# Output projection, second norm, relation features and scores of a two-layer graph network, from three loops into one

## Chip, cores, metric

One core of one Trainium2 chip. The metric is the device time of one execution in microseconds (us), median of several runs.

## The reference

Two graph layers on 6250 nodes with 128 features and 206250 edges in four relations. The part that matters here lies between the two layers. The first layer ends with `out @ Wout + bout`, which is added to `x`. Then comes `h = max(layernorm(x), 0)`, and the second layer needs, for each node and each of the four relations, a feature row and scores:

```python
x_rel = jnp.einsum('ni,rio->rno', x, W).reshape(R, N, H, D)   # R=4, H=4 heads, D=32
cat = jnp.concatenate([src_feat, dst_feat], axis=-1)          # rows of x_rel
alpha = jnp.sum(cat * a, axis=-1)                             # a = attn[edge_types], 2*D long
```

So a node has 4 x 4 source scores and 4 x 4 destination scores, each the sum over 32 features of a feature times an attention number.

## The kernel before

Nodes lie in 49 blocks (`WINDOWS`) of 128, one node per partition. The program is a row of stages, each a block of instruction streams for the five engines, and each stage starts when the one before it is over. In a stage every engine runs a software pipeline: the helper `pipelined` (L47) takes a list of steps, and in round t of an engine's stream step number s works on block t - s, step 0 first. `None` in the list leaves a number unused. Engines meet only through semaphores; each engine's stream is in order. With few blocks per turn the steady part is a hardware loop; if the turn is as long as the count, all is written out.

Before and after the stretch in question stand a sum over edges (`weighted_sums`, TensorE line L1321, VectorE line L1310), and the stage that sends the features to the edges (its first load is L1526). Between them, three stages:

- **Output projection** (L1348 to L1406). For each block ScalarE copies the sums (L1371), TensorE transposes them (L1388), ScalarE copies the result out of PSUM (L1377), TensorE multiplies by `w_out` (L1393) and adds the bias with a matmul of one row (L1394), VectorE adds to `x_sb` (L1404). Buffers are six deep in SBUF and three in PSUM. SyncE loads the two weights at the start.
- **Second norm** (`layernorm_relu_input`, L309 to L331, which the first layer also used). Five wide VectorE instructions over all 49 x 128 numbers of a partition (L318, L320, L321, L322, L325), with small ones between them and one square root on ScalarE (L330).
- **Features and scores** (L1409 to L1492). SyncE first loads the four relation matrices and the attention numbers, spread to all partitions (L1432, L1433). For each block ScalarE applies the Relu (L1441), TensorE transposes (L1463), ScalarE copies (L1447), TensorE multiplies by all four relation matrices at once, 512 columns (L1469), ScalarE keeps the features (L1451), and VectorE forms the scores with two products of 512 numbers (L1484, L1485) and two sums (L1488, L1490).

An fp32 matmul in the source is two matmul instructions and two weight loads on the chip; a transpose is one of each.

Of the kernel before, what the change touches and what calls it, by code (L numbers as in the profile page):

```python
# [77 lines left out]
def gnn_kernel(nc, x, src, dst, edge_attr, edge_type, Wq, Wk, Wv, Wek, Wev, Wexp, Wout, bout, W_rel, attn, out):  # L78
# [1262 lines left out]
    with ExitStack() as sums:  # L1341
# [5 lines left out]
        with ExitStack() as st:  # L1347
            w_out = sb(st, [P, D])  # L1348
            b_out = sb(st, [1, D])
            rows = sb(st, [P, SLOTS, D])  # L1350
            rows_t = sb(st, [P, SLOTS, P])
            ps_t = [ps(st, [P, 512]) for _ in range(BANKS)]
            ps_out = [ps(st, [P, 512]) for _ in range(BANKS)]
            weights = sem("weights")
            copied = sem("copied")
            turned = sem("turned")
            turned_copied = sem("turned_copied")
            projected = sem("projected")
            added = sem("added")
            with nc.Block() as block:  # L1360
# [5 lines left out]

                @block.scalar
                def _(act):
                    def copy_rows(i, slot, turn):
                        wait(act, turned, i - SLOTS + 1)  # L1370
                        nc.scalar.activation(rows[:, slot, :], total[:, bass.ds(i, 1), :].rearrange("p a d -> p (a d)"),  # L1371
                                             ACT.Copy).then_inc(copied, 1)

                    def copy_turned(i, slot, turn):
                        act.wait_ge(turned, i + 1)
                        wait(act, projected, i - SLOTS + 1)
                        nc.scalar.activation(rows_t[:, slot, :], ps_t[slot % BANKS][:, 0:P], ACT.Copy).then_inc(turned_copied, 1)  # L1377

                    pipelined(act, WINDOWS, [copy_rows, copy_turned])

                @block.tensor
                def _(pe):
                    pe.wait_ge(weights, 32)

                    def turn_rows(i, slot, turn):
                        pe.wait_ge(copied, i + 1)
                        wait(pe, turned_copied, i - BANKS + 1)
                        nc.tensor.transpose(ps_t[slot % BANKS][:, 0:P], rows[:, slot, :], ident[:, :]).then_inc(turned, 1)  # L1388

                    def project(i, slot, turn):  # L1390
                        pe.wait_ge(turned_copied, i + 1)
                        wait(pe, added, i - BANKS + 1)
                        nc.tensor.matmul(ps_out[slot % BANKS][:, 0:D], rows_t[:, slot, :], w_out[:, :], start=True, stop=False)  # L1393
                        nc.tensor.matmul(ps_out[slot % BANKS][:, 0:D], ones[0:1, :], b_out[:, :], start=False,  # L1394
                                         stop=True).then_inc(projected, 1)

                    pipelined(pe, WINDOWS, [turn_rows, project])

                @block.vector
                def _(dve):  # L1400
                    def add(i, slot, turn):
                        dve.wait_ge(projected, i + 1)
                        here = x_sb[:, bass.ds(i, 1), :].rearrange("p a d -> p (a d)")
                        nc.vector.tensor_tensor(here, here, ps_out[slot % BANKS][:, 0:D], ALU.add).then_inc(added, 1)  # L1404

                    pipelined(dve, WINDOWS, [add])  # L1406


    with ExitStack() as st:  # L1409
        hn = sb(st, [P, WINDOWS, D])  # L1410
        layernorm_relu_input(hn)
        w_all = sb(st, [P, R, D])
        attn_all = sb(st, [P, R * H1, 2 * HD1])
        h = sb(st, [P, SLOTS, D])
        h_t = sb(st, [P, SLOTS, P])
        product = sb(st, [P, 2, R * H1, HD1])
# [382 lines left out]
```

## Time and profile before

| | us |
|---|---|
| median of 3 runs (9910.06 to 9911.7) | 9911.25 |
| the profiled execution's own time | 9912.99 |
| its span | 9911.3 |
| TensorE busy | 8044.1 |
| VectorE busy | 6935.5 |
| GpSimd busy | 6391.1 |
| ScalarE busy | 3278.0 |

The busy times are sums over the whole program, whose stages are bound by different engines; what one stage costs is read from its own stretch. PE is TensorE's matmuls, PEld its weight loads, DVE VectorE, ACT ScalarE, SP SyncE. PEclk is the granted clock of TensorE, 1.00 for 2.4 GHz and 0.50 for 1.2 GHz.

### The profile page before, as it was taken

To read this page: it belongs to the slowest core of one execution; us is meant where nothing else is said; L and a number is where in the kernel's file an instruction comes from. 1 tells how busy PE (TensorE), PEld (TensorE's weight loads), DVE (VectorE), ACT (ScalarE), POOL (GpSimd) and SP (SyncE) were. 2 spreads that over 40 slices of the span, in tenths; PEclk is the share of its full clock that TensorE was granted. 3 is DMA by queue.
4 is the path that set the end of the run, shared out by engine and by line. 5 is a ranking of instruction groups with operands and counts; after the bars stand their busy time and mean duration, and the time that the engine had idled before them with its cause. 6 is when DMAs were issued, how large, how long until landed. Compare 5 with 4: busy or idle time off the path is not lost. (4 is left out here: it accounts for less than half of the span.)

```text
span 9911.3 us, 254100 instructions
## 1 busy us (share of the span) xinstructions
PE 8044.1 (81%) x66809; PEld 7050.4 (71%) x66810; DVE 6935.5 (70%) x12639; ACT 3278.0 (33%) x10728; POOL 6391.1 (64%) x5980
## 2 busy tenths in 40 slices
PE   6999999999979999999505777988888885883577
PEld 4669999999878888888504663877777775552565
DVE  9989999998845555555497996433333332998899
ACT  0137777777723333333130002222222221222000
POOL 1237777777777777777448990677777777000787
PEclk8889999999989999999758995999999998555899
DMA  6843333333378888888606770222222221442677
GB/s 190 250 122 102 102 103 105 105 105 105 105 194 220 220 219 219 220 220 219 184 15 198 201 193 4 54 58 58 58 58 59 58 58 48 23 23 36 177 189 182
DMA packets 2207406, 1253.61 MB, mean 126 GB/s; under 512 B 1125526, under 2 KB 2014699, under 8 KB 2205904
## 3 DMA queue, kind: packets, MB, share of 16 engines
q1 hardware_dynamic: 1191266, 532.29, 21.0%
q0 software_dynamic: 212416, 558.32, 18.4%
q10 hardware_dynamic: 803630, 161.82, 8.1%
q8 instruction: 49, 0.80, 0.0%
q14 instruction: 45, 0.37, 0.0%
HBM read 745.07 MB, written 510.05 MB: 127 GB/s over the span
## 5 line engine op out<-in xcount | busy, mean ns | idle before, releaser
L1538 POOL DMA_INDIRECT by_dst<-sb x1660 | 1680.9, 1013 | 784.7 <-issue 505.4
L693 POOL DMA_INDIRECT by_src<-sb x1612 | 1608.1, 998 | 552.2 <-issue 469.7
L911 POOL DMA_INDIRECT sb<-kv_table,sb x1660 | 1569.6, 946 | 522.3 <-issue 469.6
L1564 PE MATMUL ps<-sb 128*128 x13280 | 1601.3, 279 | 364.3 <-ACT sb L1586 363.7
L1564 PEld LDWEIGHTS ps<-sb 128*128 128x128 f32 x13280 | 1526.2, 190 | 453.5 <-issue 453.5
L1321 PE MATMUL ps<-sb 128*128 128x128 f32 x7216 | 1026.2, 286 | 564.5 <-DVE sb L1299 270.5
L1321 PEld LDWEIGHTS ps<-sb 128*128 128x128 f32 x7216 | 877.2, 192 | 713.2 <-issue 308.1
L1284 POOL TENSOR_TENSOR sb<-sb 128x512 f32<-128x512 f32 x902 | 1232.9, 1390 | 152.2 <-DMA sb<-by_dst 106.3
L788 PE MATMUL ps<-sb 128*128 128x49 f32 (+1 forms) x6448 | 1264.6, 311 | 0.0
L1299 DVE SCALAR_TENSOR_TENSOR sb<-sb 128x512 f32<-128x512 f32 x902 | 1212.2, 1344 | 0.1
L972 DVE TENSOR_TENSOR sb<-sb,ps 128x1024 f32<-128x1024 f32 x415 | 506.8, 1221 | 998.9 <-DMA sb<-kv_table,sb 982.2
L788 PEld LDWEIGHTS ps<-sb 128*128 128x128 f32 x6448 | 1023.5, 201 | 8.8 <-issue 2.6
L1599 DVE TENSOR_SCALAR sb<-sb 128x512 f32<-128x512 f32 x1660 | 695.0, 482 | 398.7 <-ACT sb L1578 319.5
L1002 PE MATMUL ps<-sb 128*128 128x256 f32 x3320 | 820.6, 390 | 115.0 <-DVE sb L972 109.1
L1002 PEld LDWEIGHTS ps<-sb 128*128 128x128 f32 x3320 | 601.7, 191 | 255.7 <-issue 175.8
L718 ACT ACTIVATE sb<-ps 128x245 f32<-128x245 f32 x1612 | 597.9, 371 | 529.7 <-PE ps L772 470.3
L791 PE MATMUL ps<-sb 128*128 128x49 bf16 (+1 forms) x3224 | 699.4, 217 | 0.0
L1605 DVE TENSOR_SCALAR sb<-sb 128x4 f32<-128x4 f32 x415 | 70.3, 169 | 881.0 <-DMA by_dst<-sb 881.0
L772 PE MATMUL ps<-sb 128*128 128x49 bf16 (+1 forms) x3224 | 633.3, 285 | 18.3 <-issue 15.9
L1099 POOL TENSOR_TENSOR sb<-sb 128x1660 f32<-128x1660 f32 x12 | 59.8, 4980 | 873.0 <-DVE sb L1207 873.0
L1581 ACT ACTIVATE sb<-sb 128x16 f32<-128x16 f32 x415 | 90.4, 218 | 1540.9 <-DMA by_dst<-sb 1540.9
L733 ACT ACTIVATE sb<-sb 128x196 f32<-128x196 f32 x1612 | 571.3, 360 | 0.4 <-DVE sb L826 0.4
(230 smaller groups left out, 16022.2 us busy)
## 6 DMA issues: line engine op xcount, KB each, us to landing
sb<-values SPq DMA_DIRECT2D x451, 256.0 KB, 3.1
sb<-by_dst SPq DMA_DIRECT2D x451, 256.0 KB, 3.5
by_src<-sb POOLq DMA_DIRECT2D x83, 1360.0 KB
sb<-by_src SPq DMA_DIRECT2D x415, 272.0 KB
values<-sb ACTq DMA_DIRECT2D x415, 256.0 KB
sb<-in_edge_attr SPq DMA_DIRECT2D x381, 256.0 KB
sb<-kv_table,sb POOLq DMA_INDIRECT x1660
by_dst<-sb POOLq DMA_INDIRECT x1660
```

Of the source, the lines that this page charges most:

```text
L693: pool.indirect_dma_start(by_src[:, :], bass.IndirectOffsetOnAxis(ap=index[:, slot, j:j + 1], axis=0), rows[:, slot, j, :], None, bounds_c ...
L772: last = nc.tensor.matmul(ps_table[:, keys_of[n]], hot[:, slot, :, n * TILES + j], hot_hi[:, slot, keys_of[n], j], start=False, stop=True, ...
L788: nc.tensor.matmul(found_of(slot, n, j), hot_t[:, slot % BANKS, n, j, :], table[:, slot % BANKS, j, keys_of[n]], start=True, stop=False, s ...
L791: last = nc.tensor.matmul(found_of(slot, n, j), same[:, slot % 2, n, j, :], ones_bf[:, 0:width], start=False, stop=True, skip_group_check= ...
L911: pool.indirect_dma_start(kv[:, slot, j, :], None, kv_table[:, :], bass.IndirectOffsetOnAxis(ap=target[:, slot, j:j + 1], axis=0)).then_in ...
L1002: last = nc.tensor.matmul(ps_kv[:, j, :], edge_t[:, slot % BANKS, j * P:(j + 1) * P], w_e[:, :, :].rearrange("p a d -> p (a d)"), start=Tr ...
L1284: pool.tensor_tensor(by_head, by_head, weight[:, slot, :].rearrange("p (j c) -> p j c", j=TILES)[:, :, 0:heads].unsqueeze(3) .to_broadcast ...
L1299: v.scalar_tensor_tensor(pick[:, slot % PICKS, :, :], weight[:, slot, :].rearrange("p (j c) -> p j c", j=TILES)[:, :, key:key + 1] .to_bro ...
L1321: last = nc.tensor.matmul(ps_sum[slot % BANKS][:, 0:D], pick[:, slot % PICKS, j, :], value[:, slot, j, :], start=(j == 0), stop=(j == TILE ...
L1538: pool.indirect_dma_start(by_dst[:, :], bass.IndirectOffsetOnAxis(ap=index[:, slot, j:j + 1], axis=0), rows[:, slot, j, :], None, bounds_c ...
L1564: last = nc.tensor.matmul(ps_feat[slot % 2][:, j, 0:FEAT], pick[:, slot % 2, t, j * P:(j + 1) * P], features[:, bass.ds(w[j], 1), t, :].re ...
L1599: last = v.tensor_scalar(pick[:, slot % 2, t, :], sources[:, slot % BANKS, :], row1[:, t:t + 1], None, ALU.is_equal)
```

## The change

One stage takes the place of the three. Its loop runs over the 49 blocks, written out. Its steps per engine, in the order of a round, with the block that each works on in round t:

- TensorE: `turn_rows` (t), `project` (t-1), `turn_h` (t-7), `relations` (t-8).
- ScalarE: `copy_rows` (t), `take_root` (t-5), `rectify` (t-6), `keep` (t-8).
- VectorE: `add` (t), `average` (t-1), `centre` (t-2), `spread_of` (t-3), `invert` (t-5), `copy_h` (t-7), `keep_scores` (t-8), and once, in round 4, `score_columns`.

The norm is taken block by block. The scores no longer come from the features: `score_columns` multiplies the relation matrices by the attention numbers once and sums over each head, which gives 32 columns (`w_score`), and `relations` multiplies the normed block by them in a matmul of its own. ScalarE's first copy of the sums (L1371) is gone; TensorE reads them where they lie. All loads stand at the start of the one stage. The transposes have one PSUM buffer each, the products two.

The diff, cut to its core:

```diff
...
+            NEAR, FAR = 4, 10
+            PAIR = 2 * R * H1
...
+            rows_t = sb(st, [P, NEAR, P])
+            centred = sb(st, [P, FAR, D])
...
+            ps_rows = ps(st, [P, 512])
+            ps_out = [ps(st, [P, 512]) for _ in range(2)]
+            ps_h = ps(st, [P, 512])
+            ps_feat = [ps(st, [P, R, D]) for _ in range(2)]
+            ps_score = [ps(st, [P, 512]) for _ in range(2)]
...
             with nc.Block() as block:
...
                 def _(sp):
...
-                    pipelined(act, WINDOWS, [copy_rows, copy_turned])
+                    for r in range(R):
+                        sp.dma_start(w_all[:, r, :], W_rel[r, :, :]).then_inc(relation_weights, 16)
+                    sp.dma_start(attn_all[:, :, :].rearrange("p a b -> p (a b)"),
+                                 attn.rearrange("(o a) b c -> o (a b c)", o=1).to_broadcast([P, R * H1 * 2 * HD1])
+                                 ).then_inc(relation_weights, 16)
                 @block.tensor
                 def _(pe):
                     pe.wait_ge(weights, 32)
                     def turn_rows(i, slot, turn):
-                        pe.wait_ge(copied, i + 1)
-                        wait(pe, turned_copied, i - BANKS + 1)
-                        nc.tensor.transpose(ps_t[slot % BANKS][:, 0:P], rows[:, slot, :], ident[:, :]).then_inc(turned, 1)
+                        wait(pe, rows_copied, i)
+                        nc.tensor.transpose(ps_rows[:, 0:P], total[:, i, :], ident[:, :]).then_inc(rows_turned, 1)
                     def project(i, slot, turn):
-                        pe.wait_ge(turned_copied, i + 1)
...
+                        pe.wait_ge(rows_copied, i + 1)
+                        wait(pe, added, i - 1)
+                        nc.tensor.matmul(ps_out[i % 2][:, 0:D], rows_t[:, i % NEAR, :], w_out[:, :], start=True, stop=False)
+                        nc.tensor.matmul(ps_out[i % 2][:, 0:D], ones[0:1, :], b_out[:, :], start=False,
                                          stop=True).then_inc(projected, 1)
-                    pipelined(pe, WINDOWS, [turn_rows, project])
+                    def turn_h(i, slot, turn):
+                        pe.wait_ge(rectified, i + 1)
+                        wait(pe, h_copied, i)
+                        nc.tensor.transpose(ps_h[:, 0:P], h[:, i % NEAR, :], ident[:, :]).then_inc(h_turned, 1)
+                    def relations(i, slot, turn):
+                        pe.wait_ge(h_copied, i + 1)
+                        if i == 0:
+                            pe.wait_ge(relation_weights, (R + 1) * 16)
+                            pe.wait_ge(score_weights, 2)
+                        wait(pe, kept, i - 1)
+                        wait(pe, scored, i - 1)
+                        nc.tensor.matmul(ps_feat[i % 2][:, :, :].rearrange("p r d -> p (r d)"), h_t[:, i % NEAR, :],
+                                         w_all[:, :, :].rearrange("p r d -> p (r d)"), start=True, stop=True)
+                        nc.tensor.matmul(ps_score[i % 2][:, 0:PAIR], h_t[:, i % NEAR, :], w_score[:, :], start=True,
+                                         stop=True).then_inc(featured, 1)
+                    pipelined(pe, WINDOWS, [turn_rows, project] + [None] * 5 + [turn_h, relations], WINDOWS)
+                @block.scalar
+                def _(act):
+                    a = nc.scalar
+                    act.wait_ge(averaged, 1)
+                    def copy_rows(i, slot, turn):
+                        act.wait_ge(rows_turned, i + 1)
+                        wait(act, projected, i - NEAR + 1)
+                        a.activation(rows_t[:, i % NEAR, :], ps_rows[:, 0:P], ACT.Copy).then_inc(rows_copied, 1)
+                    def take_root(i, slot, turn):
+                        act.wait_ge(squared, i + 1)
+                        a.activation(root[:, i:i + 1], square_sum[:, i:i + 1], ACT.Sqrt, bias=eps[:, 0:1],
+                                     scale=1.0 / D).then_inc(rooted, 1)
+                    def rectify(i, slot, turn):
+                        act.wait_ge(inverted, i + 1)
+                        wait(act, h_turned, i - NEAR + 1)
+                        a.activation(h[:, i % NEAR, :], centred[:, i % FAR, :], ACT.Relu,
+                                     scale=over_root[:, i:i + 1]).then_inc(rectified, 1)
+                    def keep(i, slot, turn):
+                        act.wait_ge(featured, i + 1)
+                        a.activation(features[:, i, :, 0:D], ps_feat[i % 2][:, :, :], ACT.Copy).then_inc(kept, 1)
+                    pipelined(act, WINDOWS, [copy_rows] + [None] * 4 + [take_root, rectify, None, keep], WINDOWS)
                 @block.vector
                 def _(dve):
+                    v = nc.vector
+                    v.memset(eps[:, :], EPS).then_inc(averaged, 1)
                     def add(i, slot, turn):
                         dve.wait_ge(projected, i + 1)
...
-                    pipelined(dve, WINDOWS, [add])
...
-        layernorm_relu_input(hn)
...
-                pipelined(act, WINDOWS, [rectify, copy_turned, keep])
...
-                    wait(pe, turned_copied, i - BANKS + 1)
-                    nc.tensor.transpose(ps_t[slot % BANKS][:, 0:P], h[:, slot, :], ident[:, :]).then_inc(turned, 1)
...
-                    pe.wait_ge(turned_copied, i + 1)
...
-                pipelined(pe, WINDOWS, [turn_h, project])
...
-                    v.tensor_tensor(product[:, 0, :, :], feat, attn_all[:, :, 0:HD1], ALU.mult)
-                    v.tensor_tensor(product[:, 1, :, :], feat, attn_all[:, :, HD1:2 * HD1],
...
-                    v.tensor_reduce(features[:, bass.ds(i, 1), :, D:FEAT].rearrange("p a r h -> p (a r) h"),
...
-                    v.tensor_reduce(dst_score[:, bass.ds(i, 1), :].rearrange("p a c -> p (a c)"),
...
-                pipelined(dve, WINDOWS, [score])
+                        v.scalar_tensor_tensor(x_sb[:, i, :], ps_out[i % 2][:, 0:D], 1.0, x_sb[:, i, :], ALU.mult, ALU.add,
+                                               accum_out=whole_sum[:, i:i + 1]).then_inc(added, 1)
+                    def average(i, slot, turn):
+                        dve.wait_ge(added, i + 1)
+                        v.tensor_scalar(mean[:, i:i + 1], whole_sum[:, i:i + 1], 1.0 / D, None,
+                                        ALU.mult).then_inc(averaged, 1)
+                    def centre(i, slot, turn):
+                        dve.wait_ge(averaged, i + 2)
+                        wait(dve, rectified, i - FAR + 1)
+                        v.tensor_scalar(centred[:, i % FAR, :], x_sb[:, i, :], mean[:, i:i + 1], None,
+                                        ALU.subtract).then_inc(centred_ready, 1)
+                    def spread_of(i, slot, turn):
+                        dve.wait_ge(centred_ready, i + 1)
+                        wait(dve, squared, i - NEAR + 1)
+                        v.scalar_tensor_tensor(square[:, i % NEAR, :], centred[:, i % FAR, :], 1.0, centred[:, i % FAR, :], ALU.mult,
+                                               ALU.mult, accum_out=square_sum[:, i:i + 1]).then_inc(squared, 1)
+                    def invert(i, slot, turn):
+                        dve.wait_ge(rooted, i + 1)
+                        v.reciprocal(over_root[:, i:i + 1], root[:, i:i + 1]).then_inc(inverted, 1)
+                    def copy_h(i, slot, turn):
+                        dve.wait_ge(h_turned, i + 1)
+                        wait(dve, featured, i - NEAR + 1)
+                        v.tensor_copy(h_t[:, i % NEAR, :], ps_h[:, 0:P]).then_inc(h_copied, 1)
+                    def keep_scores(i, slot, turn):
+                        dve.wait_ge(featured, i + 1)
+                        v.tensor_copy(features[:, i, :, D:FEAT],
+                                      ps_score[i % 2][:, 0:R * H1].rearrange("p (r h) -> p r h", h=H1))
+                        v.tensor_copy(dst_score[:, i, :], ps_score[i % 2][:, R * H1:PAIR]).then_inc(scored, 1)
+                    def score_columns(i, slot, turn):
+                        if i == 0:
+                            dve.wait_ge(relation_weights, (R + 1) * 16)
+                            by_head = w_all[:, :, :].rearrange("p r (h d) -> p (r h) d", h=H1)
+                            for k in range(2):
+                                v.tensor_tensor(product[:, k, :, :], by_head, attn_all[:, :, k * HD1:(k + 1) * HD1],
+                                                ALU.mult).then_inc(multiplied, 1)
+                            for k in range(2):
+                                dve.wait_ge(multiplied, k + 1)
+                                v.tensor_reduce(w_score[:, k * R * H1:(k + 1) * R * H1], product[:, k, :, :], AX_X,
+                                                ALU.add).then_inc(score_weights, 1)
+                    pipelined(dve, WINDOWS, [add, average, centre, spread_of, score_columns, invert, None, copy_h,
+                                             keep_scores], WINDOWS)
...
```

## Rows read from the trace of the kernel before

**Rows 1.** Windows: us, PE, PEld, DVE, ACT, POOL busy, PEclk, DMA share, GB/s.

```profile
5951.90:6029.20 77.30, 76.41 (x245) 54.11 (x245) 14.09 (x49) 24.11 (x96) 0.00 (x0) 0.50 0.00 0
6029.20:6064.20 35.00, 0.00 (x0) 0.00 (x0) 34.11 (x8) 1.62 (x2) 0.00 (x0) 0.50 0.00 0
6064.20:6069.80 5.60, 0.00 (x0) 0.00 (x0) 0.00 (x0) 0.51 (x2) 0.00 (x0) 0.50 0.48 142
6069.80:6210.80 141.00, 105.87 (x147) 34.53 (x147) 125.81 (x196) 46.80 (x145) 0.00 (x0) 0.54 0.00 0
6074.00:6082.00 8.00, 4.79 (x12) 1.86 (x11) 7.58 (x13) 3.84 (x12) 0.00 (x0) 0.93 0.00 1
```

**Rows 2.** Timeline where the first loop starts: start, us, engine, line, operation.

```profile
5949.63 0.29 DVE L1310 TENSOR_TENSOR sb<-sb,ps 128x128 f32 x1 [0.61 <-PE ps L1321]
5951.93 0.44 PE L1388 MATMUL ps<-sb 128*128 128x128 f32 x2 [2.45 <-DMA sb<-in_L_gnn_bout]
```

**Rows 3.** Timeline, one block of the output projection.

```profile
5960.29 0.47 PE L1388 MATMUL ps<-sb 128*128 128x128 f32 x1
5960.56 0.63 PE L1393 MATMUL ps<-sb 128*128 128x128 f32 x2
5961.12 0.79 PE L1394 MATMUL ps<-sb 1*128 1x128 f32 x2
5961.85 0.47 PE L1388 MATMUL ps<-sb 128*128 128x128 f32 x1
5961.95 0.29 DVE L1404 TENSOR_TENSOR sb<-sb,ps 128x128 f32<-128x128 f32 x1 [1.27 <-PE ps L1394]
```

**Rows 4.** Timeline around the second norm: the table load, first instruction behind it.

```profile
6029.21 1.28 ACT L330 ACT_TABLE_LOAD   x1 [2.89 <-PEq L1360]
6064.24 0.51 ACT L1441 ACTIVATE sb<-sb 128x128 f32<-128x128 f32 x2 [7.51 <-PEq L305]
```

**Rows 5.** Timeline, one block of features and scores, low clock.

```profile
6191.17 0.69 DVE L1484 TENSOR_TENSOR sb<-ps,sb 128x512 f32<-128x512 f32 x1
6191.28 2.04 PE L1469 MATMUL ps<-sb 128*128 128x512 f32 x2 [0.57 <-DVE sb L1490]
6191.78 0.68 DVE L1485 TENSOR_TENSOR sb<-ps,sb 128x512 f32<-128x512 f32 x1
6193.12 0.42 PE L1463 MATMUL ps<-sb 128*128 128x128 f32 x1
6193.36 0.60 ACT L1451 ACTIVATE sb<-ps 128x512 f32<-128x512 f32 x1 [1.87 <-PE ps L1469]
```

**Rows 6.** Timeline, two sums that VectorE takes along (softmax).

```profile
5074.54 1.89 DVE L1221 SCALAR_TENSOR_TENSOR sb<-sb 128x1660 f32<-128x1660 f32 x1
5076.36 0.08 DVE L1221 DVE_READ_ACCUMULATOR sb<-sb 128x1 f32 x1
5076.48 1.89 DVE L1221 SCALAR_TENSOR_TENSOR sb<-sb 128x1660 f32<-128x1660 f32 x1
```

**Rows 7.** Source views of small VectorE instructions.

```profile
L319 DVE TENSOR_SCALAR sb<-sb x2: 191/191/191, 53.1 to 6036.0; 128x49 f32<-128x49 f32 x2
L324 DVE RECIPROCAL sb<-sb x2: 466/466/466, 73.8 to 6056.8; 128x49 f32<-128x49 f32 x2
```

**Rows 8.** Timeline, handoff from VectorE to TensorE, matmuls at the upper clock.

```profile
5571.59 0.28 DVE L1310 TENSOR_TENSOR sb<-sb,ps 128x128 f32 x1
5571.90 1.15 PE L1321 MATMUL ps<-sb 128*128 128x128 f32 x8 [0.47 <-DVE sb L1310]
```

**Rows 9.** Timeline, one block of features and scores at the upper clock.

```profile
6076.24 1.10 PE L1469 MATMUL ps<-sb 128*128 128x512 f32 x2 [0.21 <-DVE sb L1490]
6077.18 0.27 PE L1463 MATMUL ps<-sb 128*128 128x128 f32 x1
```

**Rows 10.** Timeline, end of the stretch.

```profile
6210.09 0.68 DVE L1490 TENSOR_REDUCE sb<-sb 128x16 f32<-128x512 f32 x1
6212.19 0.94 SPq L1526 DMA_DIRECT2D sb<-scores  x2
```

More of the change, by code:

```diff
@@ L1347, in gnn_kernel @@
         with ExitStack() as st:
+            NEAR, FAR = 4, 10
+            PAIR = 2 * R * H1
             w_out = sb(st, [P, D])
             b_out = sb(st, [1, D])
[L1350 to L1353, printed above, removed]
-            weights = sem("weights")
-            copied = sem("copied")
-            turned = sem("turned")
-            turned_copied = sem("turned_copied")
+            w_all = sb(st, [P, R, D])
+            attn_all = sb(st, [P, R * H1, 2 * HD1])
+            product = sb(st, [P, 2, R * H1, HD1])
+            w_score = sb(st, [P, PAIR])
+            eps = sb(st, [P, 1])
+            whole_sum = sb(st, [P, WINDOWS])
+            mean = sb(st, [P, WINDOWS])
+            square_sum = sb(st, [P, WINDOWS])
+            root = sb(st, [P, WINDOWS])
+            over_root = sb(st, [P, WINDOWS])
+            rows_t = sb(st, [P, NEAR, P])
+            centred = sb(st, [P, FAR, D])
+            square = sb(st, [P, NEAR, D])
+            h = sb(st, [P, NEAR, D])
+            h_t = sb(st, [P, NEAR, P])
+            ps_rows = ps(st, [P, 512])
[3 more added lines that the diff above has]
+            ps_score = [ps(st, [P, 512]) for _ in range(2)]
+            weights = sem("weights")
+            relation_weights = sem("relation_weights")
+            multiplied = sem("multiplied")
+            score_weights = sem("score_weights")
+            rows_turned = sem("rows_turned")
+            rows_copied = sem("rows_copied")
             projected = sem("projected")
             added = sem("added")
+            averaged = sem("averaged")
+            centred_ready = sem("centred_ready")
+            squared = sem("squared")
+            rooted = sem("rooted")
+            inverted = sem("inverted")
+            rectified = sem("rectified")
+            h_turned = sem("h_turned")
+            h_copied = sem("h_copied")
+            featured = sem("featured")
+            kept = sem("kept")
+            scored = sem("scored")
             with nc.Block() as block:
@@ L1365, in _ @@
                     sp.dma_start(b_out[:, :], bout.rearrange("(a d) -> a d", a=1)).then_inc(weights, 16)
[L1367 to L1377, printed above, removed]
-                    pipelined(act, WINDOWS, [copy_rows, copy_turned])
+                    for r in range(R):
[3 more added lines that the diff above has]
+                                 ).then_inc(relation_weights, 16)
                 @block.tensor
```

67 lines of the change are left out of this document (removed).

## The prediction

> **What bounds the kernel now.** I first read the windows of the stretch [rows 1]. GpSimd does nothing in any of them and no transfer runs but the short loads, so this is a closed piece of the program: what the new stage takes longer or shorter, the execution does. The stretch goes from the end of the last addition of the sum, 5949.63 + 0.29 = 5949.92 [rows 2], to the first load of the next stage at 6212.19 [rows 10]: **262.3 us**. It has four parts. The projection loop takes 77.3 us, with PE busy in nearly all of it; the norm 35.0 us, VectorE alone; then 5.6 us in which everything waits for the relation matrices and attention numbers; then 141.0 us of features and scores, where VectorE is busy for 125.8 [rows 1]. The granted clock is 0.50 in the first three and 0.54 in the last, so TensorE is at its lower level (1.2 GHz) nearly throughout, though the stage before ran its matmuls at the upper one [rows 1, 8].
>
> Then the timelines, for the period of a block. In the projection TensorE sets the pace: from one transpose to the next 5961.85 - 5960.29 = 1.56 us [rows 3]. In the last loop VectorE sets it: four instructions of nearly 0.69 us, each starting about 0.61 after the one before where nothing is waited for (6191.17 to 6191.78), besides short waits [rows 5]; 141.0 / 49 = 2.88 us a block.
>
> **What goes.** The norm's 35 us as a stage, the second wait for loads (5.6), two stage changes, VectorE's four wide instructions per block, ScalarE's first copy. By busy time alone that would be a large gain. The question is how the new order of waits ties the engines together.
>
> **The new loop is a ring.** I follow one round t. TensorE issues `turn_rows` (t), `project` (t-1), `turn_h` (t-7), `relations` (t-8), in that order. `turn_h` (t-7) waits until `copy_h` (t-8) is done (one PSUM buffer), and `relations` (t-8) needs the same copy. VectorE makes that copy in its round t-1, behind `add` (t-1), which waits for `project` (t-1): the instruction just ahead of `turn_h` in TensorE's queue. So in each full round TensorE stands while VectorE does `add`, `average`, `centre`, `spread_of`, `invert`, `copy_h`, and VectorE stands while TensorE does `turn_h`, `relations`, `turn_rows`, `project`. The period is the sum, not the larger. ScalarE's instructions lie beside it: `rectify` for a `turn_h` is issued a round earlier, and the copy, root, Relu and copy of a round come to well under 2 us with 0.60 the longest [rows 5]. Only if a round fell to that would they show.
>
> TensorE's part, lower clock. From a transpose to the next matmul 0.27 (5960.29 to 5960.56) [rows 3]. The 512-column pair until the next transpose: 6193.12 - 6191.28 = 1.84 [rows 5]. The score pair with 32 columns is not in the trace. Its streaming is short but it has two weight loads; it can't take less than a transpose with its one load, 0.27, nor more than the bias pair with 128 columns at the same clock, 5961.85 - 5961.12 = 0.73 [rows 3]. I take 0.50, near the other 128-column pair (5960.56 to 5961.12, 0.56). From `turn_rows` to the start of `add`: 5961.95 - 5960.29 = 1.66 [rows 3]. Sum 0.27 + 1.84 + 0.50 + 1.66 = **4.27 us**.
>
> VectorE's part. An instruction's successor starts about 0.08 before its end (0.69 against 0.61) [rows 5]. `add` is 0.29 long [rows 3] and now keeps a sum: that is a second instruction, and the next one starts 5076.48 - 5076.36 = 0.12 after it starts [rows 6]; so 0.21 + 0.12 = 0.33. `spread_of` likewise 0.33. `average` 0.11, by the narrow instruction of 0.191 [rows 7]. `centre` has 128 numbers, between that 0.191 and the 0.29 of the addition: 0.24, so 0.16. `invert` has one number: at least like `average`, 0.11, at most the 0.466 of 49 numbers [rows 7]; I take 0.11. `copy_h` 0.29 to its end, as the addition from PSUM, and 0.03 to TensorE's start (5571.87 to 5571.90) [rows 8]. Sum **1.36 us**; if nothing overlaps, 6 x 0.08 = 0.48 more, and at best, with `centre` as short as `average` and the sums free, 0.29 less.
>
> The page "VectorE: DVE Perf Modes" of the Trainium skill (section on the TRN2 errata) speaks against this cutting up: a fixed cost per instruction, so tiles of 512 or more are advised. By its cycles (120 + 128 from PSUM, 58 + 128 from SBUF) `add` would be about 0.26 us, an estimate from that page, where the row has 0.29; with such lengths the ring would be about 0.1 us shorter and the total some 4 us lower.
>
> **The sum.** A full round is 4.27 + 1.36 = 5.63 us, twice the 2.88 of the old last loop, yet it replaces 1.56 + 0.71 (norm) + 2.88.
> - Start: the first transpose still waits for the first two loads, 5951.93 - 5949.92 = 2.0 us [rows 2]. The other loads took 5.6 us [rows 1] and are wanted in round 4: hidden by the first rounds, at worst 1 us. The one table load, 1.28 [rows 4], finds ScalarE idle at the start.
> - Rounds 0 to 7 at 1.56: 12.5. `score_columns` puts four instructions of 0.61 ahead of VectorE's later additions, partly seen, and the first norm has to run through: together 3.5. So 16.0.
> - Rounds 8 to 48: 41 x 5.63 = 230.8.
> - Round 49 has no transpose of sums: 5.4. Rounds 50 to 56 have no `add` ahead of the copy, so TensorE alone sets them: 7 x (0.27 + 1.84 + 0.50) = 18.3.
> - Tail: the last copy of the features starts 6193.36 - 6193.12 = 0.24 behind the matmul and takes 0.60 [rows 5]; 0.9. Out of the stage: 6212.19 - 6210.77 = 1.4 [rows 10].
>
> Together 2.0 + 16.0 + 230.8 + 5.4 + 18.3 + 0.9 + 1.4 = 274.8 us. The last loop before had a mean clock of 0.54, that is a twelfth of its time at the upper level [rows 1]; the same share of 41 rounds is 3 or 4, each 1.87 shorter (below): 6 us. So **269 us against 262.3, +6.5 us**. The profiled execution would go from 9912.99 to about 9919.5; the median lay 1.7 below it, so 9917.8; I say **9917**. That is no change: a measurement of this kernel tells about 0.2%, 19.8 us.
>
> **Rivals.**
> - The upper clock holds (chance 0.27). TensorE rose twice in the last loop after crowded matmuls, the first time for most of 6074 to 6082 at 0.93, and fell again [rows 1]. At the upper clock: the 512-column pair 6077.18 - 6076.24 = 0.94 [rows 9], a matmul with its load 1.15 / 8 = 0.14 [rows 8], hence the score pair 0.28 and three steps of the projection 0.43, the two transposes 0.2 each and 0.35 to the addition, all estimates from these rows. TensorE 2.40, round 3.76: 1.87 less. Over 41 rounds that is 77, in the seven last 8: 190 us, and with some dozen blocks before it rises about 196, so **9845**. For it: the new bursts of 4.3 us are denser than those before, with 512 columns and 128-column pairs in a row. Against: the projection loop, with PE all but always busy, never left 0.50 [rows 1], and here 1.36 us of standing is added to each round.
> - No ring (0.05): if I have an offset wrong by one and TensorE need not wait, a round is 4.27, 41 x 1.36 = 56 us less: **9862**.
> - Slower (0.14): the ring's handoffs are dearer. Place: VectorE's six instructions each waiting for a semaphore so that none overlaps (+0.48), and the score pair as long as the bias pair (+0.23). At full price 41 x 0.71 + 7 x 0.23 = 31 us above the 269: **9949**. It decides from 13 us above my sum, a round of 5.95 instead of 5.63. For it: several of these instructions have two waits; against: in the last loop VectorE's instructions do overlap [rows 5].
> - The Sqrt among copies could reload ScalarE's table twice a block (2 x 1.28). Behind the norm the first Relu ran with no load [rows 4], so one table serves all; and ScalarE has over 3 us of room in a round of 5.63. Counted under slower.
>
> **How the numbers follow.** Same 0.54 for the forecast; its own range is 9899 to 9931. Faster 0.32: the clock and no ring. Slower 0.14. The range for 8 in 10 reaches down through the clock's case and up past the bounds of the small terms: 9838 to 9937.
>
> **What would show it.** Right: one stage of about 269 us from the last addition to L1526's counterpart; a round near 5.6 us; in it TensorE idle for 1.2 to 1.5 us with `copy_h` as releaser, VectorE idle over 4 us with `project` as releaser; PEclk near 0.5; one table load; all other stages unchanged. Wrong: PEclk well above 0.6 with rounds under 4 us; VectorE's `add` following on without a wait; a score pair above 0.7 or below 0.3.

## The result and the profile after

| us | before | after |
|---|---|---|
| median (5 runs of each in this comparison) | 9911.25 (9910.06 to 9911.7) | 9855.14 (9847.88 to 9863.66) |
| profiled execution, its span | 9912.99, 9911.3 | 9847.88, 9846.3 |
| the stretch from the last addition of the sum to the next stage's first load | 262.3 | 188.4 |
| the last sum over edges, from its first matmul to its last | 661.1 | 670.6 |

The ratio is 0.9944, interval 0.9933 to 0.9956: 0.56% faster, where 9917 and no change were forecast; the range of 9838 to 9937 holds it. The stretch now lasts from 5948.66 to 6137.04, 73.9 us less than in [rows 2, 10]. The span fell by 65.0 only. The first sum (658.5) and all stages between the stretch and the last sum (3016) are as they were; the last sum gave 9.5 us back. The profiled execution after is the fastest of its five, 7 us below their median, so 188.4 is a short value of its stretch.

In the kernel after, TensorE's steps are at L1409 (`turn_rows`), L1414 and L1415 (`project`), L1421 (`turn_h`), L1430 and L1432 (`relations`), VectorE's at L1471 (`add`), L1476, L1482, L1488, L1493, L1498 (`copy_h`), L1502 and L1504. Its stretch in windows, as in [rows 1]:

```profile
5948.70:5966.50 17.80, 12.82 (x43) 9.01 (x43) 7.74 (x48) 5.54 (x17) 0.00 (x0) 0.59 0.15 49
5966.50:6020.00 53.50, 41.34 (x108) 25.07 (x108) 11.96 (x100) 13.93 (x42) 0.00 (x0) 0.50 0.00 1
6020.00:6122.00 102.00, 65.19 (x303) 41.73 (x301) 36.13 (x304) 40.88 (x122) 0.00 (x0) 1.00 0.00 1
```

From 5966.5 on every engine is idle for part of each round, PE included. The difference between the second and third line is the granted clock: 0.50, then 1.00 (2.4 GHz) for 102 us. Before, it was 0.50 and 0.54 [rows 1]. One full round at the lower clock, timeline of after:

```profile
5966.47 0.45 PE L1421 MATMUL ps<-sb 128*128 128x128 f32 x1 [1.22 <-DVE sb L1498]
5966.71 1.93 PE L1430 MATMUL ps<-sb 128*128 128x512 f32 x2
5968.43 0.47 PE L1432 MATMUL ps<-sb 128*128 128x32 f32 x2
5968.72 0.45 PE L1409 MATMUL ps<-sb 128*128 128x128 f32 x1
...
5969.53 0.79 PE L1415 MATMUL ps<-sb 1*128 1x128 f32 x2
...
5970.36 0.29 DVE L1471 SCALAR_TENSOR_TENSOR sb<-ps,sb 128x128 f32<-128x128 f32 x1 [4.03 <-PE ps L1415]
5970.57 0.08 DVE L1471 DVE_READ_ACCUMULATOR sb<-ps,sb 128x1 f32 x1
5970.57 0.15 DVE L1476 TENSOR_SCALAR sb<-sb 128x1 f32<-128x1 f32 x1
5970.64 0.28 DVE L1482 TENSOR_SCALAR sb<-sb 128x128 f32<-128x128 f32 x1
5970.83 0.29 DVE L1488 SCALAR_TENSOR_TENSOR sb<-sb 128x128 f32<-128x128 f32 x1
5971.04 0.08 DVE L1488 DVE_READ_ACCUMULATOR sb<-sb 128x1 f32 x1
5971.04 0.16 DVE L1493 RECIPROCAL sb<-sb 128x1 f32<-128x1 f32 x1
5971.12 0.27 DVE L1498 COPY sb<-ps 128x128 f32<-128x128 f32 x1
...
5971.54 0.45 PE L1421 MATMUL ps<-sb 128*128 128x128 f32 x1 [1.22 <-DVE sb L1498]
```

This is the ring. TensorE works from 5966.47 to the end of L1415 while VectorE stands for 4.03 us; then VectorE runs six instructions and two accumulator reads while TensorE stands for 1.22 us, released by `copy_h` (L1498). The round is 5971.54 - 5966.47 = 5.07 us. Ten rounds last that long; the eleventh takes 4.73, and thirty take 3.36, of which this is one's beginning and end:

```profile
6062.22 0.30 PE L1421 MATMUL ps<-sb 128*128 128x128 f32 x1 [1.22 <-DVE sb L1498]
...
6064.40 0.29 DVE L1471 SCALAR_TENSOR_TENSOR sb<-ps,sb 128x128 f32<-128x128 f32 x1 [2.16 <-PE ps L1415]
...
6065.57 0.30 PE L1421 MATMUL ps<-sb 128*128 128x128 f32 x1 [1.21 <-DVE sb L1498]
```

The wait for L1498 is the same 1.2 us, and from `add` to the next `turn_h` it is 1.17 us (6064.40 to 6065.57) against 1.18: VectorE's part didn't change with TensorE's clock, only TensorE's part shrank. The waits of 6022 to 6120 say it in sum (waited for in total, times, longest):

```profile
DVE sb L1471 <- PE ps L1415: 63.0, 29, 2.3
...
PE ps L1421 <- DVE sb L1498: 36.5, 30, 1.2
```

The 9.5 us of the last sum are in the groups by line, in the same place of both; first before (9240 to 9880), then after (9170 to 9810):

```profile
L1299 DVE SCALAR_TENSOR_TENSOR sb<-sb 128x512 f32<-128x512 f32 x437 | 588.4, 1347 | 0.0
L1284 POOL TENSOR_TENSOR sb<-sb 128x512 f32<-128x512 f32 x436 | 554.0, 1280 | 87.3 <-DMA sb<-by_dst 79.5
```

```profile
L1299 DVE SCALAR_TENSOR_TENSOR sb<-sb 128x512 f32<-128x512 f32 x431 | 587.9, 1364 | 0.0
L1284 POOL TENSOR_TENSOR sb<-sb 128x512 f32<-128x512 f32 x429 | 506.5, 1185 | 134.8 <-DMA sb<-by_dst 131.4
```

VectorE bounds that sum (no idle time ahead of L1299), and its instruction (`choose`, L1299) is 17 ns longer in the mean; over all 451 of them that is 7.7 of the 9.5 us (614.96 against 607.24 us). Another 0.9 us is a wait of VectorE for TensorE at L1310 (at 9728), which the kernel before doesn't have. GpSimd waits more for `by_dst`. Nothing in that code was changed.

### The profile page after: what moved, and what is told of

It is laid out like the page before. It is cut to its first block and busy times, and to the rows that moved or that the text cites. A ratio compares the mean times of both kernels' runs of the same rounds, so it can differ in the third digit from the quotient of the medians.

```text
span 9846.3 us, 253964 instructions
## 1 busy us (share of the span) xinstructions
PE 7993.2 (81%) x66907; PEld 7042.7 (72%) x66908; DVE 6833.7 (69%) x12881; ACT 3274.3 (33%) x10678; POOL 6357.0 (65%) x5980
## 5 line engine op out<-in xcount | busy, mean ns | idle before, releaser
L1284 POOL TENSOR_TENSOR sb<-sb 128x512 f32<-128x512 f32 x902 | 1195.2, 1346 | 200.2 <-DMA sb<-by_dst 158.9
L1299 DVE SCALAR_TENSOR_TENSOR sb<-sb 128x512 f32<-128x512 f32 x902 | 1220.0, 1353 | 0.1
L340 DVE TENSOR_TENSOR sb<-sb 128x1024 bf16<-128x1024 bf16 x806 | 639.2, 793 | 0.3 <-PEq L305 0.3
```

What stands on the lines that cost most here:

```text
L340: nc.vector.tensor_tensor(hot, low[:, bass.ds(i, 1), :, :].rearrange("p a n j -> p (a n j)").unsqueeze(1) .to_broadcast([P, P, 2 * TILES]) ...
L1284: pool.tensor_tensor(by_head, by_head, weight[:, slot, :].rearrange("p (j c) -> p j c", j=TILES)[:, :, 0:heads].unsqueeze(3) .to_broadcast ...
L1299: v.scalar_tensor_tensor(pick[:, slot % PICKS, :, :], weight[:, slot, :].rearrange("p (j c) -> p j c", j=TILES)[:, :, key:key + 1] .to_bro ...
```

## The experiments

Each kernel was timed in five rounds against the kernel before. Stretch, last sum and clock are those of its profiled execution.

**VectorE's oldest block first.** The steps of VectorE in reverse order, so that `copy_h` and `keep_scores` stand ahead of `add`:

```diff
-                                             keep_scores], WINDOWS)
+                                             keep_scores], WINDOWS, newest_last=True)
```

> VectorE's steps of a round in the opposite order (the oldest block first: keep_scores, copy_h, invert, spread_of, centre, average, add); not one instruction more or less. Ring theory: copy_h no longer stands behind add, so TensorE need not wait for it; a round is TensorE's own time, 5.05 - 1.2 = 3.8 us at the lower clock (in place of 5.05) and 1.9 to 2.1 at the upper (in place of 3.36). The stage takes 105 to 130 us in place of 188, the whole 9775 to 9800 us. Rival, that the gain came from fewer VectorE instructions and no ring counts: the order on one engine changes nothing, 9848 to 9864 us as the changed kernel.

Measured: 9782.86 us (9781.53 to 9792.19), ratio 0.9872 (0.9857 to 0.9888). The stretch is 122.6 us. Two transposes of neighbouring rounds:

```profile
6029.65 0.31 PE L1409 MATMUL ps<-sb 128*128 128x128 f32 x1
...
6031.69 0.31 PE L1409 MATMUL ps<-sb 128*128 128x128 f32 x1
```

A round is 2.04 us at the upper clock instead of 3.36, and 3.79 at the lower instead of 5.07, and no step of TensorE's in the one shown has a wait for another engine. The clock is low for 23.9 us of this stretch and for 68 of the changed kernel's. The same work, in another order, takes 65.8 us less in the stretch: the ring is shown. On the whole kernel's time it cost 72 us, more than the change gained (56).

**Filler matmuls** of 512 columns, which write a buffer that is later overwritten: four ahead of TensorE's wait for the weights, and in a second kernel two more in each of rounds 0 to 7.

```diff
+                    for _ in range(4):
+                        nc.tensor.matmul(ps_feat[1][:, :, :].rearrange("p r d -> p (r d)"), ident[:, :],
+                                         total[:, 0:R, :].rearrange("p r d -> p (r d)"), start=True, stop=True)
                     pe.wait_ge(weights, 32)
...
+                        for _ in range(2 if i < 8 else 0):
+                            nc.tensor.matmul(ps_feat[1][:, :, :].rearrange("p r d -> p (r d)"), ident[:, :],
```

> The changed kernel with four matmuls of 512 columns on TensorE while it waits for the first loads (their result is overwritten). Clock theory: TensorE enters the loop at the upper clock and holds it, so the 54 us at 5.05 us a round become 11 rounds of 3.36, 18 us less, and the first eight rounds go from 1.55 to about 1.0, 4 us less: 9820 to 9835 us, and the runs lie within 5 us instead of 16. Rival, that the clock falls again in the sparse rounds 0 to 7 whatever came before: no change, 9845 to 9865 us.

> The changed kernel with four matmuls of 512 columns ahead of the loop and two in each of the rounds 0 to 7 (results overwritten), so that the sparse first rounds are dense. Clock theory: TensorE keeps the upper clock from the first full round on; the rounds at 5.05 us go, 10 x 1.69 = 17 us, the filler costs some 5: 9822 to 9835 us, and the runs lie within 4 us of each other in place of 16. Rival, that the full rounds themselves let the clock fall for a while: 9835 to 9865 us with the same spread.

Measured: 9834.36 (9827.25 to 9856.9), ratio 0.9923 (0.9909 to 0.9936), and 9836.22 (9832.94 to 9872.63), 0.9931 (0.9919 to 0.9943). With four, the granted clock stayed at 1.00 until 5968.0, was 0.50 for 68 us and 1.00 again from 6036; the stretch, 190.5 us, is no shorter in the profiled execution, which was the slowest of the five. The median is where the clock theory had put it (9820 to 9835), but the runs lie 30 us apart and not within 5, and over the whole execution the mean granted clock was 0.918 in the run of 9827.25 and 0.913 in that of 9856.9. With the further ones the 0.50 shrank to 6.8 us and the stretch to 179.5; the median is 1 us above the forecast range. So filler moves the stretch of lower clock and shortens it at best, at the price of some us of its own. One of six runs took 9872.63, with a mean clock of 0.912 against 0.917 or 0.918 in the others: when the clock falls and rises is not fixed by the program.

**A longer ring, and ScalarE beside it.** In one kernel VectorE writes 512 numbers more in `spread_of`, inside the ring. In the other ScalarE copies 512 numbers more ahead of `keep`.

```diff
-                        wait(dve, squared, i - NEAR + 1)
+                        wait(dve, squared, i)
+                        v.memset(extra[:, :], 0.0)
```

```diff
                         act.wait_ge(featured, i + 1)
+                        wait(act, kept, i)
+                        a.activation(extra[:, :], total[:, 0:R, :].rearrange("p r d -> p (r d)"), ACT.Copy)
```

> The changed kernel with one more VectorE instruction in each spread_of, a memset of 512 numbers (about 0.4 us from start to start), inside the ring. Ring theory: every full round gets 0.4 us longer, 41 x 0.4 = 16 us, and if TensorE is then too idle to hold the upper clock up to 41 x 1.7 more: 9870 to 9935 us. Rival, that VectorE has room (it is idle for over half of each round): no change, 9845 to 9865 us.

> The changed kernel with one more ScalarE instruction of 512 numbers (about 0.6 us) in each keep, beside the ring as I read it. Ring theory: ScalarE has 1.6 us of work in a round of 3.36, so 0.5 us more is not seen: 9845 to 9868 us. Rival, that ScalarE is part of the ring: 41 x 0.5 = 20 us more or above, 9870 us and up.

Measured: 9910.9 (9904.87 to 9914.73), ratio 1.0 (0.9991 to 1.0009), with VectorE's write; 9849.41 (9837.67 to 9856.73), 0.9935 (0.9922 to 0.9948), with ScalarE's copy. The second is the changed kernel's time within its spread, though ScalarE had a copy of 512 numbers more to do in each round: it is outside the ring. The first, timeline and a window of 190 us (columns as before):

```profile
6060.53 0.45 PE L1422 MATMUL ps<-sb 128*128 128x128 f32 x1 [1.70 <-DVE sb L1500]
...
6065.04 0.48 DVE L1489 MEMSET sb<- 128x512 f32 x1
...
6066.09 0.45 PE L1422 MATMUL ps<-sb 128*128 128x128 f32 x1 [1.70 <-DVE sb L1500]
```

```profile
5970.00:6160.00 190.00, 127.28 (x362) 78.35 (x363) 59.78 (x405) 48.89 (x145) 0.00 (x0) 0.58 0.00 0
```

TensorE waits 1.70 instead of 1.22, a round is 5.56 us, and the clock no longer holds its upper level (mean 0.58): it rises eleven times in the full rounds and falls again each time after a few microseconds (it is 1.00 from 6012.2 to 6015.6, for one). The stretch is 247.5 us. Half a microsecond in the ring cost 59: some 20 for the ring's own length (41 x 0.49), and the rest through the clock. This comes near what the forecast described, a round near 5.6 at the lower clock, and it is then a kernel without gain.

**The scores alone.** The three stages and their loops as before; only the scores come from a matmul with 32 columns, made from the relation matrices and the attention numbers, copied by VectorE.

```diff
+                    nc.tensor.matmul(ps_score[slot % 2][:, 0:2 * R * H1], h_t[:, slot, :], w_score[:, :], start=True,
+                                     stop=True).then_inc(projected, 1)
...
-                    v.tensor_tensor(product[:, 0, :, :], feat, attn_all[:, :, 0:HD1], ALU.mult)
...
+                    v.tensor_copy(dst_score[:, bass.ds(i, 1), :].rearrange("p a c -> p (a c)"),
+                                  ps_score[slot % 2][:, R * H1:2 * R * H1]).then_inc(scored, 1)
```

> The kernel before, with its three stages and loops, and only the scores taken over: 32 columns from relation matrices times attention numbers, one more matmul a block, two small VectorE copies in place of four instructions of 0.69 us. If VectorE bound that loop and TensorE comes next, a block goes from 2.88 to about 2.2 us at the lower clock, 30 us less and 3 back for the columns, about 9884 us; if the denser matmuls also hold the upper clock, 1.3 us a block, about 9840 us. Rival, that the scores were never the bound because the wait between ScalarE and TensorE takes their place: 9905 us or more.

Measured: 9836.16 (9835.09 to 9837.77), ratio 0.9925 (0.9912 to 0.9938). The forecast's case of a clock that holds (about 9840) came. The stretch is 188.1 us, as with the whole change, and the last sum 661.7. Most of its last loop (PE, PEld, DVE, ACT, POOL busy, PEclk):

```profile
6078.00:6137.00 59.00, 57.30 (x233) 33.20 (x231) 13.91 (x94) 44.63 (x139) 0.00 (x0) 1.00 0.00 0
```

141.0 us [rows 1] became 67 (6069.4 to 6136.0), with the making of the columns: TensorE is no longer held up by VectorE, is busy for 57.30 of 59.00, and runs at the upper clock. No run separates these two. At the lower clock a block would take TensorE 0.27 + 2.01 = 2.28 us, by [rows 3] and the low round of the kernel after; by this estimate the loop would be 112 us, so that some 29 us come from taking the scores off VectorE and the other 45 from the clock.

**Written out, not merged.** The kernel before, with its three loops written out for each block and nothing else.

```diff
-                    pipelined(act, WINDOWS, [copy_rows, copy_turned])
+                    pipelined(act, WINDOWS, [whole_turn(copy_rows), whole_turn(copy_turned)], WINDOWS)
...
```

> The kernel before with its three loops written out in full in place of a hardware loop, all else the same. In the changed kernel and in the three kernels run so far the last sum over edges, which no edit touches, takes 671 us in place of 661. If the writing out does that (by where the program or its data come to lie), it shows here: stretch 262 us as before within 2, last sum 671, in all about 9919 us. If it comes from the changed stage itself, the last sum stays at 661 and the whole at 9907 to 9912.

Measured: 9905.94 (9901.65 to 9911.78), ratio 0.9995 (0.9986 to 1.0004); stretch 257.1, 5 us less than before, last sum 661.2. Writing out is neither the gain, but for these few us, nor the cause of the longer last sum.

**Merged, with the old scores.** The changed kernel with VectorE's four instructions of 512 numbers in place of the score matmul and the two small copies.

```diff
-                        nc.tensor.matmul(ps_score[i % 2][:, 0:PAIR], h_t[:, i % NEAR, :], w_score[:, :], start=True,
-                                         stop=True).then_inc(featured, 1)
...
-                    pipelined(dve, WINDOWS, [add, average, centre, spread_of, score_columns, invert, None, copy_h,
-                                             keep_scores], WINDOWS)
+                    pipelined(dve, WINDOWS, [add, average, centre, spread_of, None, invert, None, copy_h,
+                                             score], WINDOWS)
```

> The merged stage without its score part: the scores are formed from the features by VectorE's four instructions of 512 numbers, as before the change, and the 32-column matmul and the once-made columns are gone. Theory: the ring stays, and the four instructions (2.6 us) lie beside TensorE's part of it, so a round is 4.8 to 4.9 us at the lower clock, 3.8 to 4.0 at the upper; the clock rises as in the changed kernel, the stage takes 205 to 225 us, the last sum 671, and the time is 9865 to 9890: merging alone is worth some 40 us, and merging and scores do not add up. Rival: without the score part merging is worth nothing, the clock stays low, the stage takes 260 to 270 and the time is 9917 or more.

Measured: 9851.94 (9848.79 to 9860.87), ratio 0.9939 (0.9926 to 0.9953); stretch 192.6, below the 205 to 225 expected, because the clock rose earlier and the round was shorter. The last sum is 671.1. Windows of it at the upper and the lower clock:

```profile
5977.60:6022.00 44.40, 25.44 (x104) 14.98 (x104) 43.35 (x155) 17.03 (x53) 0.00 (x0) 1.00 0.00 1
6022.00:6032.20 10.20, 7.77 (x21) 4.36 (x19) 8.05 (x26) 3.62 (x11) 0.00 (x0) 0.51 0.00 0
```

A round is 3.45 us at the upper clock (4.75 at the lower), and VectorE is busy for 43.35 of 44.40: its 2.6 us of scores fill just the time in which the ring let it stand. So either part alone takes some 70 us off the stretch (merging 69.7, scores 74.2), and both together 73.9. They don't add up, since in the merged loop the score part removes work that was hidden. The whole times say the same: 0.9939 of the kernel before for merging alone, 0.9944 for both, with intervals that overlap, and 0.9925 for the scores alone, whose last sum is not longer. In each of the three the clock is at 1.00 for a good part of the stretch, as it is not before.

**Where the last sum's 10 us come from.** Merging left two stages fewer. To the fastest kernel two small stages were added, ahead of the merged stage in one kernel, behind it in the other; a third kernel is the kernel before with the same two.

```diff
+        for name in ("pause", "pause_again"):
+            paused = sem(name)
+            with nc.Block() as block:
+
+                @block.vector
+                def _(dve):
+                    nc.vector.memset(ones[:, :], 1.0).then_inc(paused, 1)
+                    dve.wait_ge(paused, 1)
```

> VectorE's oldest block first, as in e1_oldest_first (9782.9 us, stage 122.6, last sum over edges 671.8), and ahead of the merged stage two stages of their own in which VectorE only writes the ones again, so that there are as many stages as before the change, and the instruction streams of the engines without work there are as long. Theory: the 10 us that the last sum lost in every merged kernel come from where the later code lies. Then the last sum is back at about 661, the two small stages cost about 3 us, and the time is 9775 to 9778. Rival: it has another cause (what was written last, or the data); then the last sum stays at 671 and the time is 9786.

> As e8_two_blocks, but the two small stages stand behind the merged stage, so that TensorE doesn't stand longer ahead of it. Theory: for the last sum it only counts what lies ahead of its code, not what was run just before the merged stage: it takes 661 us, VectorE's instruction of 512 numbers in it 1346 ns as in e8, not 1364 to 1368 as in the changed kernel and e1; the merged stage is back at 122.6 with the small stages 3 us more, and the time is 9770 to 9777. Rival: in e8 the later start of the merged stage did it; then the last sum is at 671 and the time 9784 to 9788.

> The kernel before with the same two small stages ahead of its three. If the number of stages ahead of the last sum decides by where the code comes to lie, this may lift the last sum from 661 to 671 as taking two away did, and the time to 9923; if a place two stages further is as good as the old one, the last sum stays at 661 and the time is 9913 to 9915. The latter would be so too if it were the merged loop and not the place that costs the 10 us, so only a rise decides: it would show that no part of the change is needed for it.

Measured:

| | us | ratio | stretch | last sum |
|---|---|---|---|---|
| oldest first | 9782.86 | 0.9872 | 122.6 | 671.8 |
| the same, two stages ahead | 9779.29 (9771.62 to 9787.51) | 0.9864 (0.9848 to 0.9879) | 131.2 | 660.5 |
| the same, two stages behind | 9784.4 (9777.29 to 9784.59) | 0.9866 (0.9851 to 0.9881) | 132.7 | 661.0 |
| before, two stages ahead | 9919.33 (9917.53 to 9921.67) | 1.0004 (0.9995 to 1.0013) | 265.1 | 660.7 |

Two stages that write ones, in either place, bring the last sum back to 661. With them ahead, over 9120 to 9750:

```profile
L1299 DVE SCALAR_TENSOR_TENSOR sb<-sb 128x512 f32<-128x512 f32 x430 | 578.3, 1345 | 0.0
L1284 POOL TENSOR_TENSOR sb<-sb 128x512 f32<-128x512 f32 x430 | 544.9, 1277 | 87.0 <-DMA sb<-by_dst 80.9
```

These are the numbers of the kernel before again. So neither the merged loop nor what it wrote lengthens the last sum, but something that depends on the stages ahead of it. The last sum of the kernel before doesn't change with two more (660.7), so not every number matters. How it does so is open: that the code comes to lie elsewhere was my theory, and no run shows places. What happens in the sum can be seen in the timeline of the changed kernel:

```profile
9401.76 1.05 POOL L1284 TENSOR_TENSOR sb<-sb 128x512 f32<-128x512 f32 x1 [0.67 <-DMA sb<-by_dst]
9401.76 1.59 DVE L1299 SCALAR_TENSOR_TENSOR sb<-sb 128x512 f32<-128x512 f32 x1
9403.16 1.11 POOL L1284 TENSOR_TENSOR sb<-sb 128x512 f32<-128x512 f32 x1 [0.34 <-DMA sb<-by_dst]
9403.28 0.28 DVE L1310 TENSOR_TENSOR sb<-sb,ps 128x128 f32 x1
9403.48 1.33 DVE L1299 SCALAR_TENSOR_TENSOR sb<-sb 128x512 f32<-128x512 f32 x1
```

Where GpSimd's instruction starts together with VectorE's, VectorE's takes up to 1.6 us in place of 1.33; where it starts 0.1 us ahead, 1.49 in the mean, 0.2 us ahead, 1.40, and from 0.3 us on 1.33 again. It takes over 1.36 us 131 times of 451 in the changed kernel, 61 times before, 56 with the two stages ahead. These are not all of the 10 us in every kernel: in the one with ScalarE's copy the instruction's mean is 1353 ns, and VectorE also waits 5.6 us for TensorE in that sum, at L1310; why is open. GpSimd's start hangs on the loads of `by_dst`, and its waits for them are longer there (131.4 against 79.5 us above); that this is why the two engines meet otherwise is my reading. Both medians lie above their forecasts (9775 to 9778 and 9770 to 9777), and the kernel before with two stages lies between its two. With the merged stage the total gained little, because in both profiled executions the clock stayed low for some 20 us longer at the start of the merged stage (41 and 44 us, 23.9 without them). Whether the two stages do that is open: with the same start, the part at the lower clock lasts 68 us in the changed kernel and 85 in the one with ScalarE's copy.

**Oldest first with four filler matmuls**, the edits of the first two experiments together.

> VectorE's oldest block first and four matmuls of 512 columns ahead of TensorE's wait for the weights. Theory: without the ring TensorE never stands, so the upper clock of the sum before is kept through the start, or is back within a few rounds: the stage takes 110 to 119 us instead of 122.6, the time is 9771 to 9780. Rival: the waits of the first rounds lower the clock all the same, as in e2_warm_start; then the stage is 121 to 126 us and the time 9781 to 9787.

Measured: 9779.0 (9776.01 to 9785.37), ratio 0.9865 (0.985 to 0.988). The stretch is 123.5 us, the lower clock lasted 20.5 us instead of 23.9: the rival, as far as the profile goes. Against 9782.86 the difference is within the spread.

## Why the prediction was wrong, and where it was right

- **The ring** was right, order, partners and counts: 41 full rounds, TensorE released by `copy_h`, VectorE by `project`. The order of VectorE's steps alone removes it. The rival without a ring falls.
- **The start** was right within 3 us: 18.0 forecast for rounds 0 to 7; round 8 begins with its transpose of sums 15.0 us after the last addition, and the ring as shown, from `turn_h` on, at 5966.47 - 5948.66 = 17.8. The two weights are waited for as before, the table load (L1449, 5958.16, 1.28 us) fell in round 5 and not at the start, and held nothing up.
- **VectorE's part** was 1.36 in the sum, 1.18 measured, from 5970.36 to 5971.54. By steps: `add` 0.21 against 0.33, `average` 0.07 against 0.11, `centre` 0.19 against 0.16, `spread_of` 0.21 against 0.33, `invert` 0.08 against 0.11, `copy_h` with the handoff 0.42 against 0.32. The failing term is the kept sum: I had counted 0.12 for it by [rows 6], but the accumulator read and the next instruction start together (both at 5970.57). The Trainium skill, "VectorE: DVE Perf Modes", TRN2 errata, gives 58 cycles for SBUF sources plus the count divided by the factor of a faster mode. Without such a factor, and by its 0.96 GHz, that is an estimate of 0.19 us for 128 numbers. The trace agrees with that as the distance of two starts (5970.64 to 5970.83), not as the duration, 0.28; the section itself says that this row comes out short for the duration of a single instruction. `add` is 0.29 long again, where its row for PSUM gives 0.26.
- **The score pair** was 0.50, and measured 0.29 to the next transpose (5968.43 to 5968.72); by the ring's sum, with 2.01 from L1430 to L1409 against 1.84 without the pair, it added only 0.17. Its first weight load lies under the 512 columns (at 5967.58, in PEld). With `turn_h` 0.24 against 0.27, TensorE's part was 3.89, not 4.27, and the round 5.07, not 5.63.
- **The clock** is the step that failed. The sum kept the last loop's 0.54 and took 6 us off for 3 or 4 of 41 rounds at the upper level; measured were thirty rounds at it and one in part. Forty-one rounds of 0.56 less are 23 us; at the lower clock throughout, the stretch would have been about 250 and the kernel still inside 0.2% with the last sum's 9.5 us. But from 6020 the round was 3.36, 1.71 shorter than 5.07, thirty times: 51 us; with the seven last rounds, 1.4 instead of 2.61 each, 8 more. 274.8 - 23 - 51 - 8 is 193, the measured 188. The rival of the held clock had the round at 3.76 and the whole at 9845; it came, a third of the way in, and I had given it 0.27. That 9845 lies near the measured 9855.14 is in part luck: its round was 0.40 too long, its clock rose some six rounds too early, and the longer last sum was not in it. I argued against it from the projection loop, where PE is all but always busy and the clock stays at 0.50 [rows 1]. The same still holds after: it is again at 0.50 in the first rounds. How busy PE looks in the trace does not tell the level: 76.41 of 77.30 us at 0.50 there [rows 1], 65.19 of 102.00 at 1.00 here. What the runs show instead is that with a ring of 5.07 us the clock rose and stayed, and with one of 5.56 it did not (mean 0.58). So my error of 0.56 in the round may have decided the case, and not only its 23 us. That isn't shown: in the kernel with the ring of 5.56 all of the surplus is time in which TensorE stands, where 0.38 of my 0.56 was TensorE's own work. Why the clock rose at 6020, after ten equal rounds, stays open too.
- **Slower by dearer handoffs** fell: VectorE's instructions overlap in the ring as elsewhere, though each waits for a semaphore; only the step to TensorE is 0.10 dearer.
- **All other stages unchanged** was wrong by 9.5 us in the last sum, a cost that I had not looked for and that no row of the stretch could show.
- VectorE's four wide instructions, which I counted among what goes, were indeed the gain of the score part, but only outside the ring. With the old three stages the scores alone take off as much as the whole change (74.2 and 73.9 us of the stretch).

The fastest kernels have the merged stage with VectorE's oldest block first, 9779 to 9784 us, 1.3% below the kernel before.

## To carry over

When several engines run software pipelines over the same blocks, follow for each wait what is queued ahead of the instruction that releases it. If an engine does its newest block first, a copy that another engine wants at once stands behind work that waits for that engine, and the round becomes the sum of two parts; oldest block first undid this here, with one argument. And test the parts of a change by themselves: here each took some 70 us off the stretch and both took 74.

## What was not expected of the hardware

- With a round 0.49 us longer (5.56 against 5.07) and the same matmuls the granted clock didn't hold 1.00, and a stretch of 188 us became 59 us longer.
- A matmul pair with 32 columns behind one with 512 that uses the same rows added 0.17 us at the lower clock, with two weight loads.
- Two stages fewer ahead of a sum over edges made it 10 us longer: 670.6 to 671.8 in eight kernels, against 660.5 to 661.7 in six with as many as before or two more. VectorE's instruction of 512 numbers is stretched from 1.33 to up to 1.6 us where GpSimd's starts at the same time.
